# Four column tiles in the attention mix, row maxima turned as 16 columns, a router over two pairs, and an instruction order for each engine

**Profiler page.** The page is one execution under the profiler, slowest core; times in us unless marked ns, Lnnn a source line. Parts: engine busy times, 40 slices in busy tenths (PEclk is TensorE's granted clock), DMA queues, the critical chain, the costliest instruction groups (busy, mean ns, idle before and its releaser), DMA issues.

```text
span 456.6 us, 8815 instructions
## 1 busy us (share of the span) xinstructions
PE 372.2 (82%) x2122; PEld 249.3 (55%) x2122; DVE 312.9 (69%) x1071; ACT 291.9 (64%) x664; POOL 156.9 (34%) x196
## 2 busy tenths in 40 slices
PE   4587889999999899899999976888699567999700
PEld 2235546646546645556565553447547556999600
DVE  7325657788788688688788777656835675566446
ACT  3274597698698489569669665647865724555314
POOL 8333121232432342422532422322143164455522
PEclk9779899999999899899999998599959989999955
DMA  7613214313423432340450447611334013221053
GB/s 199 174 55 72 48 43 112 108 38 87 144 52 75 132 74 54 111 117 1 108 155 17 107 127 224 203 36 43 86 125 129 13 41 91 59 56 31 20 184 92
DMA packets 33001, 41.59 MB, mean 91 GB/s; under 512 B 4794, under 2 KB 24111, under 8 KB 32952
## 3 DMA queue, kind: packets, MB, share of 16 engines
q1 hardware_dynamic: 30680, 36.79, 30.3%
q0 software_dynamic: 2272, 4.24, 2.9%
HBM read 13.66 MB, written 14.79 MB: 62 GB/s over the span
## 4 chain that ended last, share of the span: by engine, by line
PE 57%; DVE 16%; issue 10%; ACT 5%; POOL 5%; DMA 3%; SPq 1%; DVEq 1%; POOLq 0%; ACTq 0%
PE bank L672 11%; PE bank L767 7%; PE bank L754 6%; PE bank L659 5%; PE bank L683 5%; PE bank L640 4%; PE bank L604 3%; POOL dispatched L1258 3%; PE bank L639 3%; PE bank L605 2%; PE bank L696 2%; DVE ca_nm L977 2%; ACT sa_qm L837 2%; PE bank L647 2%; DMA sa_pt<-results 1%
## 5 line engine op out<-in xcount | busy, mean ns | idle before, releaser
L896 ACT ACTIVATE sa_us<-bank,expert_b 128x128 f32<-128x128 f32 x156 | 44.3, 368 | 37.6 <-PE bank L754 22.2
L1238 POOL TENSOR_SCALAR_AFFINE_SELECT sa_pt<-sa_pt 128x512 f32<-128x512 f32 x64 | 39.4, 640 | 66.6 <-ACT sa_pt L845 66.3
L1263 POOL DMA_INDIRECT results<-sa_us,sa_pt x39 | 40.3, 1033 | 63.4 <-DVE sa_us L1173 53.5
L977 DVE TENSOR_REDUCE sa_nm<-bank 128x4 f32<-128x512 f32 x64 | 41.7, 683 | 13.6 <-PE bank L640 13.1
L754 PE MATMUL bank<-xsT,sa_pt 128*128 128x128 f32 x312 | 43.4, 284 | 5.2 <-DVE xsT L1160 3.4
L837 ACT CAST sa_qm<-bank 8x512 fp32r<-8x512 f32 x64 | 36.8, 576 | 16.4 <-PE bank L647 15.1
L767 PE MATMUL bank<-sa_over_qm,sa_us 128*128 x312 | 44.7, 288 | 2.9 <-ACT sa_us L896 1.7
L754 PEld LDWEIGHTS bank<-xsT,sa_pt 128*128 128x128 f32 x312 | 38.6, 195 | 8.6 <-DVE xsT L1160 5.4
L845 ACT ACTIVATE ca_pt<-bank 77x512 f32<-77x512 f32 x64 | 34.5, 595 | 12.1 <-PE bank L659 10.6
L767 PEld LDWEIGHTS bank<-sa_over_qm,sa_us 128*128 128x128 f32 x312 | 39.5, 198 | 4.8 <-issue 4.1
L845 ACT ACTIVATE sa_pt<-bank 128x512 f32<-128x512 f32 x64 | 34.8, 596 | 10.1 <-PE bank L659 10.0
(11 more groups left out here) (216 smaller groups left out, 846.6 us busy)
## 6 DMA issues: line engine op xcount, KB each, us to landing
dispatched<-filler SPq DMA_DIRECT2D x17, 520.0 KB, 4.5
sa_km<-sa_ku SPq DMA_DIRECT2D x32, 128.0 KB, 2.4
sa_qm<-sa_qu SPq DMA_DIRECT2D x32, 96.0 KB
ca_qm<-ca_qu SPq DMA_DIRECT2D x32, 96.0 KB
sa_pt<-dispatched SPq DMA_DIRECT2D x39, 65.0 KB
ca_km<-ca_ku SPq DMA_DIRECT2D x32, 77.0 KB, 2.1
sa_over_km<-in_e_w SPq DMA_DIRECT2D x1, 2048.0 KB, 8.6
sa_pt<-results SPq DMA_DIRECT2D x8, 256.0 KB, 5.2
```

The costliest lines, as they stand in the source:

```text
L896: act.activation(hid[n % 2][:, c, :], bank[b][:, P * (c if n < EARLY else c % 2):][:, 0:P], ACT.Gelu, bias=b1[:, bass.ds(expert * FC + c, ...
L977: dve.tensor_reduce(k.nm[:, u, g, :], bank[home_of(p)[k, "scores", u][g % 2]][:, :].rearrange("q (j n) -> q j n", j=J)[:, :, 0:k.keys], AX ...
L1263: pool.indirect_dma_start(out=results, out_offset=bass.IndirectOffsetOnAxis(ap=xs[n % RING][:, P:P + 1].bitcast(I32), axis=0), in_=ys[n % ...
```

**Old kernel.**

| | before |
|---|---|
| median of 3 runs | 452.9 us (450.37 to 452.92) |
| span of the profiled execution | 456.6 us |
| PE busy | 372.2 us (82%), 2122 instructions |
| DVE busy | 312.9 us (69%), 1071 |
| ACT busy | 291.9 us (64%), 664 |
| POOL busy | 156.9 us (34%), 196 |
| chain that ended last | PE 57%, DVE 16%, issue 10%, ACT 5%, POOL 5%, DMA 3% |

**Task.**

```python
def _attn(q_in, k_in, v_in, wq, bq, wk, bk, wv, bv, wo, bo, causal):
    Q = (q_in @ wq + bq).reshape(Bq, Sq, H, HD)          # H = 16 heads of HD = 8
    Kp = (k_in @ wk + bk).reshape(Bq, Sk, H, HD)
    V = (v_in @ wv + bv).reshape(Bq, Sk, H, HD)
    scores = jnp.einsum('bqhd,bkhd->bhqk', Q, Kp) / jnp.sqrt(jnp.float32(HD))
    if causal: scores = jnp.where(mask, scores, -jnp.inf)
    a = jax.nn.softmax(scores, axis=-1)
    return jnp.einsum('bhqk,bkhd->bqhd', a, V).reshape(Bq, Sq, Dm) @ wo + bo
def _moe(x, rw, rb, w1, b1, w2, b2):
    topw, topi = jax.lax.top_k(jax.nn.softmax(xf @ rw + rb, axis=-1), K)   # E = 8, K = 2
    topw = jax.nn.softmax(topw, axis=-1)
    combine = jnp.zeros((T, E), xf.dtype).at[jnp.arange(T)[:, None], topi].add(topw)
    h = jax.nn.gelu(jnp.einsum('td,edf->etf', xf, w1) + b1[:, None, :], approximate=False)
    eo = jnp.einsum('etf,efd->etd', h, w2) + b2[:, None, :]
    out = jnp.einsum('etd,te->td', eo, combine)
x = _layernorm(x + _attn(x, x, x, ..., True), ln1_g, ln1_b)
x = _layernorm(x + _attn(x, ctx, ctx, ..., False), ln2_g, ln2_b)
x = _layernorm(x + _moe(x, ...), ln3_g, ln3_b)
```

**Patch.**

- `mix` makes 8 products of 256 columns into four strips of 32 partitions, where there were 4 of 512 columns into strips of 64. The values operand has its ones in the middle, and its two halves serve two heads each. Both halves of a unit land in one bank, so the copy out, the four transposes of `restore` and VectorE's reciprocal and product come once for a unit instead of twice.
- `shift` turns the maxima as 16 columns into 16 rows. ScalarE rounds them, VectorE takes the rest, and two DMAs put them into two rows of the query operand, in place of four ScalarE copies of 8x512.
- The router's VectorE steps run once for two pairs, over four sequences.
- The write of the key operand moves from VectorE to ScalarE. The last step of the layer norm moves from VectorE to GpSimd, as a product and a sum.
- Each engine has an order of its own, PSUM banks are dealt out anew, and stages reach from pair p to p-4.

```diff
-        c[:, 3 * P + g] = (row % 32 < 8) & (row % GROUPS == g)
+        c[:, 3 * P + g] = row < 2
...
-        ORDER = [
-            (CA, "mix", 3, -2), (SA, "shift", 0, 0), (CA, "norm", 0, -2), (CA, "restore", 2, -2),
...
+        ORDER = {
+            "sp": [
...
+            "pe": [
+                (CA, "scores", 3, -3), (CA, "turn_heads", 1, -4), (CA, "norm", 0, -4), (CA, "project_keys", 0, -2),
...
+        def iterations(engine, steps):
+
+            order, final = ORDER[engine], FINAL[engine]
+            for i in range(-max(ahead for _, _, _, ahead in order), PAIRS - 1):
+                for k, step, u, ahead in order:
+                    if 0 <= i + ahead < PAIRS:
                         steps[step](k, i + ahead, u)
+            for k, step, u, p in final:
+                steps[step](k, p, u)
...
+            def shift(k, p, u):          # SP
+                sp.wait_ge(k.s_mt_hi, p * 2 + u + 1)
+                sp.wait_ge(k.s_mt_lo, p * 2 + u + 1)
+                if after_pair(p):
+                    sp.wait_ge(k.s_s2_ps, (p - 1) * 8 + 4 * u + 4)
+                for h in range(2):
+                    dst = k.qm[h:h + 1].rearrange("r j g n -> r (j g) n")[:, :, P * u:P * u + P]
+                    sp.dma_start(dst.bitcast(F32), k.mt[:, u, h, :].bitcast(F32)).then_inc(k.s_shift[u], 16)
...
             def shift(k, p, u):          # PE
-                pe.wait_ge(k.s_mm, p * 2 + u + 1)
+                pe.wait_ge(k.s_nm, p * 8 + 4 * u + 4)
...
-                pe.transpose(bank[...][:, 0:P], k.mm[:, u].rearrange("q j r -> q (j r)").bitcast(F32), ident).then_inc(k.s_mt_ps, 1)
+                pe.transpose(bank[...][0:HEADS, 0:P], k.nm[:, u].rearrange("q j g -> q (j g)"), ident).then_inc(k.s_mt_ps, 1)
...
-            def mix(k, p, part):         # PE
-                for g in (2 * half, 2 * half + 1):
-                    ins = pe.matmul(bank[b][64 * (g % 2):64 * (g % 2) + 64, :], k.vo[:, u, g, :], k.pt[u][:, 512 * g:512 * g + 512], start=True, stop=True)
+            def mix(k, p, u):
+                for h in range(2):
+                    for g in range(GROUPS):
+                        ins = pe.matmul(bank[b][32 * g:32 * g + 32, 256 * h:256 * h + 256], k.vo[:, u, g, 32 * h:32 * h + 32], k.pt[u][:, 512 * g + 256 * h:512 * g + 256 * h + 256], start=True, stop=True)
...
+            def restore(k, p, u):
                 for j in range(J):
-                    ins = pe.transpose(bank[b][:, P * j:P * j + P], k.us[u][:, h, P * j:P * j + P], ident)
+                    ins = pe.transpose(bank[b][:, P * j:P * j + P], k.us[u][:, 0, P * j:P * j + P], ident)
...
             def shift(k, p, u):          # ACT
-                for j in range(J):
-                    rows = slice(32 * j, 32 * j + 8)
-                    act.copy(k.qm[rows, j, :, P * u:P * u + P], src).then_inc(k.s_sha, 1)
+                act.copy(k.mt[:, u, 0, :], bank[...][0:HEADS, 0:P]).then_inc(k.s_mt_hi, 1)
...
             def gate(k, p, u):           # DVE; choose, second, place and number alike
+                if p % 2 == 0:
+                    return
...
             def norm(k, p, u):           # DVE
-                dve.scalar_tensor_tensor(out=k.x1[:, u, :], in0=k.xn[:, u, :], scalar=k.rs[:, u:u + 1], in1=k.b, op0=ALU.mult, op1=ALU.add).then_inc(k.s_x1, 1)
...
             def norm(k, p, u):           # POOL
+                pool.tensor_tensor(k.x1[:, u, :], k.xn[:, u, :], k.rs[:, u:u + 1].to_broadcast([P, D]), ALU.mult).then_inc(k.s_xs, 1)
+                pool.wait_ge(k.s_xs, n)
+                pool.tensor_tensor(k.x1[:, u, :], k.x1[:, u, :], k.b, ALU.add).then_inc(k.s_x1, 1)
```

More of the change, by code:

```diff
@@ L132, in build @@
         r.lg, r.ls, r.exl, r.p, r.eq, r.key, r.oh1, r.pm, r.eq2, r.key2, r.oh2, r.base, r.t1, r.t2 = (
-            sb(f"r_by_expert{n}", [P, 2, EXPERTS]) for n in range(14))
+            sb(f"r_by_expert{n}", [P, 4, EXPERTS]) for n in range(14))
         r.nmx, r.sm, r.rsm, r.p1, r.km, r.p2, r.km2, r.d, r.ed, r.den, r.w1 = (
[L135 to L141, removed]
+            sb(f"r_by_token{n}", [P, 4]) for n in range(11))
+        r.pos = sb("r_pos", [P, TOPK, 4])
+        r.sent = sb("r_sent", [P, 4, TOPK, ROW])
+        r.row = sb("r_row", [P, 4, TOPK], I32)
+        r.sel = sb("r_sel", [P, 4, EXPERTS], BF16)
+        r.acc = sb("r_acc", [P, 4, EXPERTS], BF16)
         r.s_xt_ps = sem("r_xt_ps")
@@ L145, in build @@
         r.s_lg_ps = sem("r_lg_ps")
+        r.s_lg = sem("r_lg")
         r.s_rt = sem("r_rt")
@@ L207, in kind @@
             k.s_nm = sem(f"{name}_nm")
-            k.s_mmh = sem(f"{name}_mmh")
-            k.s_mm = sem(f"{name}_mm")
             k.s_mt_ps = sem(f"{name}_mt_ps")
-            k.s_sha = sem(f"{name}_sha")
+            k.s_mt_hi, k.s_mt_lo = sem(f"{name}_mt_hi"), sem(f"{name}_mt_lo")
+            k.s_shift = [sem(f"{name}_shift{u}") for u in range(2)]
             k.s_s2_ps = sem(f"{name}_s2_ps")
@@ L318, in build @@
-        home = {
[L319 to L331, removed]
@@ new lines, in build @@
+        home = {
+            (CA, "mix", 0): (2,), (CA, "mix", 1): (5,), (CA, "norm", 0): (1,), (CA, "norm", 1): (4,),
+            (CA, "project", 0): (7,), (CA, "project_keys", 0): (7,), (CA, "restore", 0): (3,), (CA, "restore", 1): (5,),
+            (CA, "scores", 0): (3, 4), (CA, "scores", 1): (5, 3), (CA, "shift", 0): (4,), (CA, "shift", 1): (5,),
+            (CA, "spread_keys", 0): (2,), (CA, "spread_keys", 1): (7,), (CA, "spread_terms", 0): (1,),
+            (CA, "spread_terms", 1): (4,), (CA, "turn", 0): (1,), (CA, "turn_context", 0): (0,),
+            (CA, "turn_heads", 0): (3,), (CA, "turn_heads", 1): (4,), (CA, "values", 0): (6,), (CA, "weights", 0): (1, 0),
+            (CA, "weights", 1): (0, 3), (RT, "place", 0): (1,), (RT, "route", 0): (2, 2), (SA, "mix", 0): (2,),
+            (SA, "mix", 1): (6,), (SA, "norm", 0): (7,), (SA, "norm", 1): (1,), (SA, "project", 0): (6,),
+            (SA, "project_keys", 0): (0,), (SA, "restore", 0): (3,), (SA, "restore", 1): (6,), (SA, "scores", 0): (6, 7),
+            (SA, "scores", 1): (4, 5), (SA, "shift", 0): (6,), (SA, "shift", 1): (0,), (SA, "spread_keys", 0): (0,),
+            (SA, "spread_keys", 1): (6,), (SA, "spread_terms", 0): (1,), (SA, "spread_terms", 1): (0,),
+            (SA, "turn", 0): (4,), (SA, "turn_heads", 0): (2,), (SA, "turn_heads", 1): (4,), (SA, "values", 0): (3,),
+            (SA, "weights", 0): (2, 5), (SA, "weights", 1): (7, 1)}
@@ new lines, in build @@
+        last_home = {**home,
+            (CA, "mix", 0): (4,), (CA, "project", 0): (5,), (CA, "project_keys", 0): (6,), (CA, "restore", 0): (2,),
+            (CA, "restore", 1): (1,), (CA, "scores", 0): (5, 2), (CA, "scores", 1): (7, 2), (CA, "shift", 1): (4,),
+            (CA, "spread_keys", 0): (4,), (CA, "spread_keys", 1): (2,), (CA, "spread_terms", 0): (2,),
+            (CA, "spread_terms", 1): (1,), (CA, "turn", 0): (5,), (CA, "turn_context", 0): (2,),
+            (CA, "turn_heads", 0): (5,), (CA, "turn_heads", 1): (5,), (CA, "values", 0): (1,), (CA, "weights", 0): (1, 5),
+            (CA, "weights", 1): (5, 2), (RT, "place", 0): (2,), (RT, "route", 0): (5, 2), (SA, "mix", 0): (6,),
+            (SA, "mix", 1): (5,), (SA, "norm", 0): (1,), (SA, "norm", 1): (2,), (SA, "project", 0): (4,),
+            (SA, "project_keys", 0): (6,), (SA, "restore", 0): (5,), (SA, "restore", 1): (4,), (SA, "scores", 0): (4, 3),
+            (SA, "scores", 1): (5, 6), (SA, "shift", 0): (5,), (SA, "shift", 1): (5,), (SA, "spread_keys", 0): (2,),
+            (SA, "spread_keys", 1): (7,), (SA, "spread_terms", 0): (0,), (SA, "spread_terms", 1): (3,),
+            (SA, "turn", 0): (2,), (SA, "turn_heads", 0): (3,), (SA, "turn_heads", 1): (6,), (SA, "values", 0): (0,),
+            (SA, "weights", 0): (4, 7), (SA, "weights", 1): (5, 6)}
@@ L523, in rows @@
                     sp.wait_ge(r.s_disp, KNOWN * 4 * 16)
-                    sp.wait_ge(SA.s_u_ps, PAIRS * 4)
-                    sp.wait_ge(SA.s_t_ps, PAIRS * 4)
+                    sp.wait_ge(SA.s_u_ps, PAIRS * 2)
+                    sp.wait_ge(SA.s_t_ps, PAIRS * 2)
                 load(n)
-            iterations({"fill": fill, "turn": turn, "fetch": fetch, "spread_keys": spread_keys, "spread_terms": spread_terms, "first_layer": first_layer, "second_layer": second_layer, "rows": rows})
+            iterations("sp", {"fill": fill, "turn": turn, "fetch": fetch, "spread_keys": spread_keys, "spread_terms": spread_terms, "shift": shift, "first_layer": first_layer, "second_layer": second_layer, "rows": rows})
             sp.wait_ge(s_spare, 16)
@@ L624, in values @@
                 ins.then_inc(k.s_v_ps, 1)
-                give(home_of(p)[k, "values", u][0], k.s_vo, p + 1)
+                give(home_of(p)[k, "values", u][0], k.s_vo, p * 2 + 2)
             def scores(k, p, part):
@@ L644, in shift @@
             def shift(k, p, u):
-                pe.wait_ge(k.s_mm, p * 2 + u + 1)
```

(59 more changed lines are left out.)

442 lines of the change are left out of this document (294 added, 148 removed).

**After the run.** Run time went down by 7.9%.

The changed kernel takes 416.4 us (414.2 to 417.3), against 452.2 us before: a ratio of 0.921 (95% interval 0.918 to 0.925), 36 us less.

What follows compares the result with a forecast made beforehand. TensorE was taken to bound the kernel between 60 and 250 us. From 452.9 us, 44 us (20 restore, 24 mix) and 2 us left over from orders and pipeline depth came off, giving 407 us, range 385 to 428.

Steps and rivals of the forecast that it cites:

- What TensorE sheds: Restore and mix, 32 units: TensorE gives back 20 us and 24 us, together 44 us, between 30 and 55.
- the halved transposes: Restore: four of a unit's 8 transposes go, 0.63 us a unit, 20 us over 32 units.
- the mix: Mix of a unit: from 2.16 us to an estimated 1.4 us, saving 24 us over 32 units.
- All of it reaches the end: From 60 to 250 us: TensorE's 44 us count in full, relief of VectorE and ScalarE only where they stop it.
- Own orders and deeper stages are even.: Pair stages: own orders recover a few us of TensorE idle, filling and draining spend a few; 2 us left over.
- The DMAs of shift are hidden: Shift: the new DMAs add some 2.4 us, hidden where other steps stand between.
- the way to a slower kernel: SP's queue: a shift DMA behind another stage's wait stops TensorE, 77 us, ending about 475 us; chance of slower 0.03.
- The relief of ScalarE: ScalarE loses two copy groups of 36.8 us each and half the copies out, gains the key operand; stays below TensorE.
- The tail: Late expert slots and tail, 380 to 457 us: hardly change.

**Why the prediction was right in its time and wrong in its reason.**

**The time.** Forecast 407 us with a range of 385 to 428; measured 416.4. The direction and the size were right, the size partly by luck: the terms that were wrong, below, made up for each other.

**The main cause, as measured.** TensorE sheds 49 us of work (372.2 to 323.3 us busy), and with each engine following an order of its own about two thirds of such work reach the end. With mix and restore made twice in the changed kernel, so that TensorE has 36 of the 49 us back, the kernel took 439.4 us: so 23 of the 36 us gained come from this part of TensorE's relief. If the 13 us not given back count alike, they are worth 8 more, an estimate, which leaves some 5 for all else. But the relief has this worth only together with the rest of the change. The new mix and restore alone in the old kernel gave 447.2 us, 5.5 less; every part but the orders and their bank plan gave 485.5, 33 more. The orders alone, with the old steps, were not run, so what they are worth by themselves stays open.

**What TensorE sheds.** Forecast 44 us: 20 for the halved transposes, 24 for the mix. Measured 21 (41.5 to 20.3) and 36 (72.7 to 36.7). The mix was undervalued: I took 1.4 us a unit, between the pace of four strips side by side (1.08) and that of weight loads (1.84). It takes 1.07, so the loads of 32 columns, of which I had no row, do not limit it. Of the 57 us shed in these two steps 49 are left in TensorE's total, since the rest of its work, above all in the slots, ran at a lower granted clock.

**All of it reaches the end.** This step failed. The forecast said that TensorE at 48.3 of 50 us bounds the kernel, that its own time counts in full and that the relief of the others counts only where they stop it. Under the one list this is false. With mix and restore alone TensorE was busy 40 us less in all and fell from 94% to 83% between 60 and 250 us, with no other engine above 79%, and the kernel gained 5.5 us; the work turned into small waits for ScalarE and VectorE. Even under the new orders a third of TensorE's time is lost on the way. A busy share of 97% told that TensorE was the longest, not by how much: VectorE and ScalarE at 42 and 41 of 50 us, bound to TensorE step by step in one list, were close behind.

**"Own orders and deeper stages are even."** This was the largest error, hidden by the forecast's being a sum. Going back to the old list and bank plan, with the new steps kept, costs 69 us (485.5 against 416.4). TensorE's new list given to all engines, with its bank plan and its depth of stages, still costs 57 (473.6). So it is not mainly the depth, and most of it lies in each engine's having its own order, as far as the one list was a fair one: the steps that TensorE has no part in were placed in it by hand.

**The DMAs of shift are hidden.** True under the new orders, where TensorE waits 1.6 us for them in all, false without: shift alone in the old kernel took 497.1 us, with TensorE waiting 28 us before the shifted product for these DMAs, and with all parts but the orders it waited 36. This is the way to a slower kernel that the forecast named. Its mechanism, a DMA for shift held in SP's queue behind another stage's wait, is seen in the longest waits, of 8.0 and 7.5 us, where the DMA stood behind a filler write for 7 us; the many short waits have it only in part. Its price was taken as 2.4 us in each of 32 units, 77 us, where 36 were measured, and its sum was misreckoned: 452.9 - 44 - 2 + 77 gives 484 us, not 475. The 485.5 us measured is near that by accident, since 23 of the 69 us lost came from TensorE's records taking longer at a lower granted clock. The orders are what keeps these waits away.

**The relief of ScalarE.** Taken as nearly worthless. With the old copies (0.58 us each, four in a row) put back under the new orders the kernel took 493.9 us, 78 more, at a ScalarE 60% busy. Part of this is that those orders were made for a short step there; under the old list it is the new shift that costs 47 us. The step and its place are one choice, and no run tells what the relief of ScalarE is worth by itself.

**The tail.** Forecast to stay, and it did: in the last 77 us TensorE is busy 49.2 us before and 48.8 after. From the first slot's load to the end, a longer stretch, it is 158.5 us and 157.5.

**What to carry to other kernels.**

A nearly full engine bounds a kernel only down to the next chain. When two others stand above 80%, ask how far the first can fall before a hand-over takes its place, and try the relief alone before adding it up. In a kernel interleaved by one hand-made list, a change of a step's length or engine and the list belong together: here the relief of TensorE alone gained 5.5 us of 36, and four kernels with parts of the change left out (the old list 485.5, TensorE's list for all 473.6, the new shift alone 497.1, the old shift under the new orders 493.9) were slower than no change (452). An in-order queue is judged by what stands ahead of the step that others wait for, not by its busy share: SP's queue held a short DMA for 7 us behind a step that was not ready.

**What the runs showed of the hardware that was not expected.**

- Four strips of 32 output partitions run side by side whatever order their products are issued in: 16 records of 256 columns in float32 take 1.07 us with neighbours in different strips, 1.09 us with two products (four records) of one strip in a row, and about 4 us when all go to one strip.
- Idle time of TensorE goes with a lower granted clock, so it costs twice. In the changed kernel it is busy 4.6 of 10 us between 240 and 250 us and 5.5 of the next 10, behind the router and the dispatches, and the granted clock falls from 1.00 to 0.57 and then 0.50, the lower of its two levels (1.2 and 2.4 GHz). A mix then takes 1.94 us instead of 1.07 (two stretches, then TensorE's timeline):

```profile
240.00:250.00 10.00, 4.58 (x15) 2.49 (x13) 7.08 (x32) 1.72 (x5) 3.55 (x4) 0.57 0.74 204
250.00:260.00 10.00, 5.53 (x28) 3.01 (x29) 5.35 (x22) 3.10 (x7) 7.81 (x13) 0.50 0.23 69
...
253.06 1.94 PE L822 MATMUL bank<-ca_pt,ca_vo 77*32 77x256 f32 x16 [1.36 <-issue]
```

- Eight indirect DMAs in a row keep GpSimd for 10 us (0.96 us each and 0.30 between). Over two pairs they come as one block, as here in its timeline, ahead of a norm whose input was there at 246 us:

```profile
254.47 0.96 POOL L1421 DMA_INDIRECT dispatched<-r_sent,r_row  x1 [0.31 <-issue]
255.45 0.58 POOL L1399 TENSOR_TENSOR sa_rs<-sa_ba,half 128x1 f32<-128x1 f32 x1
```
